# Eight residual sublayers: near-half variance on VectorE, a smaller first wait, and a last half by single tiles

### What is the reference?

```python
x = x + _layernorm(_L0_attn_ref(_layernorm(x), ...))    # windowed attention with a global query
x = x + _layernorm(_L0_ffn_ref(_layernorm(x), ...))     # ternary weights, gelu
x = x + _layernorm(_L1_attn_ref(_layernorm(x), ...))    # state space scan
x = x + _layernorm(_L1_ffn_ref(_layernorm(x), ...))     # channel mix
x = x + _layernorm(_L2_attn_ref(_layernorm(x), ...))    # distance attention
x = x + _layernorm(_L2_ffn_ref(_layernorm(x), ...))     # channel mix
x = x + _layernorm(_L3_attn_ref(_layernorm(x), ...))    # angular attention
x = x + _layernorm(_L3_ffn_ref(_layernorm(x), ...))     # spiking MLP

def _L3_ffn_ref(x, W_fc, W_proj):                       # W_fc: 256 -> 1024, W_proj: 1024 -> 256
    y = jnp.square(jax.nn.relu(x @ W_fc.T)) @ W_proj.T
    ...                                                 # five steps of a threshold on y, spikes counted
```

### What does the change do?

At the seams after every sublayer but the second, the near half's variance of the new x is made by VectorE: four fused operations of one column each and one limit, ahead of the add; GpSimd keeps the two roots, and the far half as it was. In the first sublayer, three of the small loads (head16, bv, bo) go to a semaphore of their own, which is waited for where they are used. In the last sublayer, a step of the second half takes two slices of the hidden layer for one tile in place of one slice for two tiles, so tile 2 is summed in the first four of its eight steps and tile 3 in the last four.

```diff
 ...
     def vector_seam(self, eng, n, h, source, made):
 
         self.open_seam(eng, n, h, source, made)
+        if h == 0:
+            self.near_variance(eng, n)
         self.add_normed(eng, n, h)
+
+    def near_variance(self, eng, n):
+
+        steps = 3 * n * HALVES
+        eng.wait_ge(self.rstd_ready[0], n * HALVES + 1)
+        eng.wait_ge(self.cov_ready, steps + 3)
+        if n:
+            eng.wait_ge(self.grow_step, steps)
+        for t in tiles_of(0):
+            self.nc.vector.scalar_tensor_tensor(self.grown[:, t:t + 1], self.moments[0][:, t, 1:2], self.rstd[0][:, t:t + 1],
+                                                self.cross[:, t:t + 1], ALU.mult, ALU.add).then_inc(self.grow_step, 1)
+        eng.wait_ge(self.grow_step, steps + 2)
+        eng.wait_ge(self.x_var_ready, n * HALVES + 1)
+        for t in tiles_of(0):
+            self.nc.vector.scalar_tensor_tensor(self.x_var[:, t:t + 1], self.grown[:, t:t + 1], self.rstd[0][:, t:t + 1],
+                                                self.x_var[:, t:t + 1], ALU.mult, ALU.add).then_inc(
+                                                    (self.grow_step, self.x_var_ready)[t], 1)
+        eng.wait_ge(self.grow_step, steps + 3)
+        eng.wait_ge(self.x_var_ready, n * HALVES + 2)
+        part = slice(0, 2)
+        self.nc.vector.tensor_scalar(self.var[1][:, part], self.x_var[:, part], EPS, None,
+                                     ALU.max).then_inc(self.var_ready[1], 1)
 
     def invert_root(self, eng, n, side, h):
 
 ...
     def gpsimd_seam(self, eng, n):
         for h in range(HALVES):
             self.invert_root(eng, n, 0, h)
-            if n == 0 and h == 0:
-                eng.wait_ge(self.x_var_ready, 1)
-            self.next_variance(eng, n, h)
+            if h or n == 1:
+                eng.wait_ge(self.x_var_ready, n * HALVES + h + 1)
+                self.next_variance(eng, n, h)
             self.invert_root(eng, n + 1, 1, h)
 
     def keep_warm(self, count, bank):
 ...
             for par in range(2):
                 ve.tensor_scalar(bkz[:, par, :], w["bk"][:, :], w["pairs"][:, par:par + 1], None,
                                  ALU.mult).then_inc(const, 1)
+            eng.wait_ge(core.small_loaded, 48)
             first_query()
             core.tern.vector_bias(eng, 0, w, w["bo"][0:1, 0:E])
             core.tern.vector_abs(eng, 0)
 ...
             for owner, names in EARLY_SMALL:
                 for name in names:
                     tile, src = core.weights[owner]["loads"][name]
-                    eng.dma_start(tile, src).then_inc(core.weights[owner]["sem"], 16)
+                    later = owner == 0 and name in USED_LATER
+                    eng.dma_start(tile, src).then_inc(core.small_loaded if later else core.weights[owner]["sem"], 16)
             for h in range(HALVES):
                 core.copy_turned(eng, n, h)
             eng.wait_ge(w["sem"], w["count"])
 ...
             eng.wait_ge(gx_psum, 2)
             sc_e.copy(gx[:, :, :], psG3).then_inc(gx_ready, 1)
             eng.wait_ge(ctxT_psum, 1)
+            eng.wait_ge(core.small_loaded, 48)
             for c in range(EC):
                 sc_e.activation(windows(ctxT[:, c, :])[:, :, 1:1 + WIN],
                                 psCT[:, c * E:(c + 1) * E].rearrange("p (w n) -> p w n", w=NW),
 ...
         counted = s.sem("counted")
         W1, W2 = w["W1"], w["W2"]
 
+        def step_of(k):
+
+            if k < FT:
+                return (k,), tiles_of(0)
+            j = k - FT
+            return (2 * (j % 4), 2 * (j % 4) + 1), (HALVES + j // 4,)
+
+        def step_tokens(k):
+            tiles = step_of(k)[1]
+            return slice(tiles[0] * P, (tiles[-1] + 1) * P)
+
         last_y = core.last_source
 
         @block.vector
 ...
                 for k in range(h * FT, (h + 1) * FT):
                     if k == 3:
                         core.norm_x_on_scalar(eng, n, 1)
-                    f = k % FT
                     eng.wait_ge(h_psum, k + 1)
                     if k >= 2:
                         eng.wait_ge(h_ready, k - 1)
                     nc.scalar.activation(h_relu[:, k % 2, :], psH[k % RING][:, 0:TH], ACT.Relu).then_inc(relu_ready, 1)
                     eng.wait_ge(relu_ready, k + 1)
-                    nc.scalar.activation(hidden[:, f, tokens_of(h)], h_relu[:, k % 2, :], ACT.Square).then_inc(h_ready, 1)
+                    fs = step_of(k)[0]
+                    nc.scalar.activation(hidden[:, fs[0]:fs[-1] + 1, step_tokens(k)],
+                                         h_relu[:, k % 2, :].rearrange("p (f n) -> p f n", f=len(fs)),
+                                         ACT.Square).then_inc(h_ready, 1)
 
         @block.tensor
         def _(eng):
             def first_product(k):
-                h, f = divmod(k, FT)
+                fs = step_of(k)[0]
+                at = step_tokens(k)
+                width = at.stop - at.start
                 if k == 2:
                     eng.wait_ge(core.centred_ready, n * TT)
                 if k >= RING:
                     eng.wait_ge(relu_ready, k - RING + 1)
-                for c in range(EC):
-                    mm = nc.tensor.matmul(psH[k % RING][:, 0:TH], W1[:, c, f * P:(f + 1) * P],
-                                          xnT[:, c, 1 + h * TH:1 + (h + 1) * TH], start=c == 0, stop=c == EC - 1)
+                for i, f in enumerate(fs):
+                    for c in range(EC):
+                        mm = nc.tensor.matmul(psH[k % RING][:, i * width:(i + 1) * width], W1[:, c, f * P:(f + 1) * P],
+                                              xnT[:, c, 1 + at.start:1 + at.stop], start=c == 0, stop=c == EC - 1)
                 mm.then_inc(h_psum, 1)
 
-            def second_product(k, tiles):
-                f = k % FT
+            def second_product(k):
+                fs, tiles = step_of(k)
                 eng.wait_ge(h_ready, k + 1)
                 for t in tiles:
-                    mm = nc.tensor.matmul(psO[t][:, 0:E], hidden[:, f, t * P:(t + 1) * P], W2[:, f, :],
-                                          start=f == 0, stop=f == FT - 1)
-                    if f == FT - 1:
+                    for f in fs:
+                        mm = nc.tensor.matmul(psO[t][:, 0:E], hidden[:, f, t * P:(t + 1) * P], W2[:, f, :],
+                                              start=f == 0, stop=f == FT - 1)
+                    if fs[-1] == FT - 1:
                         mm.then_inc(o_psum, 1)
 
             eng.wait_ge(w["sem"], w["count"])
 ...
                 for k in range(h * FT, (h + 1) * FT):
                     first_product(k)
                     if k >= AHEAD:
-                        second_product(k - AHEAD, tiles_of((k - AHEAD) // FT))
+                        second_product(k - AHEAD)
                     if k == FT - 2:
                         core.turn(eng, n, 1)
-            for t in tiles_of(1):
-                for k in range(STEPS - AHEAD, STEPS):
-                    second_product(k, (t,))
+            for k in range(STEPS - AHEAD, STEPS):
+                second_product(k)
 
 
 HS = 8
 ...
      ("tri", "flat", (P, P)), ("rest", "flat", (P, P)), ("ones", "flat", (P, P))],
     [("W1", "mat", (E, FF)), ("W2", "mat", (FF, E))],
 ]
-EARLY_SMALL = [(0, ("bq", "bk", "head16", "pairs", "bv", "bo")), (1, ("b1", "b2"))]
+EARLY_SMALL = [(0, ("bq", "bk", "pairs", "head16", "bv", "bo")), (1, ("b1", "b2"))]
+USED_LATER = ("head16", "bv", "bo")
 ARENA = (6200, 4640)
 SUBLAYERS = [windowed_attention, gelu_mlp, state_space, rwkv_mix, distance_attention, rwkv_mix, angular_attention, spiking_mlp]
 
 ...
                 loads[name] = (tile[0:1, 0:E], src[0:1, 0:E]) if name in ("bo", "b2") else (tile, src)
                 w[name] = tile
             assert at <= ARENA[k % 2], (k, at)
-            w["loads"], w["sem"], w["count"] = loads, core.sem(f"weights{k}_loaded"), 16 * (len(loads) - (k < 2))
+            w["loads"], w["sem"], w["count"] = loads, core.sem(f"weights{k}_loaded"), 16 * (len(loads) - (0 if k > 1 else 1 if k else 4))
             weights.append(w)
 
         core.tern = TernaryWeights(core, weights[1])
```

More of the change, by code:

```diff
@@ L79, in __init__ @@
         self.Wo_loaded = self.sem("Wo_loaded")
+        self.small_loaded = self.sem("small_loaded")
         self.norm_steps = 0
```

### Where does the old version spend its time?

How to read it: one execution, slowest core, us unless ns; L and a number is a source line. 1 busy time by engine, 2 the same in 40 slices (tenths; PEclk the granted TensorE clock), 3 DMA queues, 4 the chain that set the end, 5 groups by cost and what they waited for, 6 DMA issues and landing times.

```text
span 342.4 us, 6193 instructions; the slowest of 8 cores (337.6 to 342.4 us)
## 1 busy us (share of the span) xinstructions
PE 304.2 (89%) x2394; PEld 231.6 (68%) x2394; DVE 224.5 (66%) x546; ACT 166.7 (49%) x321; POOL 126.7 (37%) x176
## 2 busy tenths in 40 slices
PE   3699989999999999999988977788999999999980
PEld 2458879885467879977765644367746668878870
DVE  5189865849888887585926889845937774330546
ACT  1256259739352145308744475948547341355430
POOL 2400060370883545523350022343324997334001
PEclk9999899999999999999999999899969999999997
DMA  6620009230000000001330000001742000000001
GB/s 146 211 85 2 3 0 303 68 94 0 0 4 2 0 2 2 2 2 51 98 94 0 2 0 2 3 0 13 260 143 104 2 1 0 2 0 0 2 15 46
DMA packets 13889, 15.09 MB, mean 44 GB/s; under 512 B 3490, under 2 KB 12708, under 8 KB 13604
## 3 DMA queue, kind: packets, MB, share of 16 engines
q1 hardware_dynamic: 12704, 14.41, 13.8%
q10 hardware_dynamic: 1156, 0.29, 0.4%
HBM read 14.17 MB, written 0.52 MB: 43 GB/s over the span
## 4 chain that ended last, share of the span: by engine, by line
PE 46%; POOL 15%; ACT 12%; issue 11%; DVE 11%; DMA 2%; ACTq 1%; POOLq 0%; DVEq 0%
PE bank L2438 5%; POOL l_Bt L1363 4%; PE bank L1066 4%; PE bank L2483 4%; PE bank L1074 4%; ACT l_wts L2005 3%; POOL l_tot L1350 2%; DMA arena<-l_bo_dram 2%; DVE l_wts L1899 2%; PE bank L2134 2%; PE bank L2059 2%; PE bank L262 2%; PE bank L283 2%; PE bank L2463 2%; POOL l_wts L1959 1%
## 5 line engine op out<-in xcount | busy, mean ns | idle before, releaser
L248 POOL TENSOR_TENSOR y_rstd<-y_var,minus_half 128x2 f32<-128x2 f32 x14 | 10.5, 751 | 91.0 <-DVE y_var L110 91.0
L1899 DVE TENSOR_SCALAR l_wts<-bank,l_k_norm 128x256 f32<-128x256 f32 (+2 forms) x72 | 31.0, 507 | 5.6 <-PE bank L2111 5.6
L262 PE MATMUL bank<-ident 128*128 128x128 f32 x154 | 22.9, 291 | 7.5 <-DMA ident<-ident_dram 5.7
L1534 PEld LDWEIGHTS bank<-l_Ct,l_Bt 64*128 64x128 f32 x448 | 25.7, 188 | 4.2 <-issue 2.4
L262 PEld LDWEIGHTS bank<-ident 128*128 128x128 f32 x154 | 20.2, 199 | 10.0 <-DMA ident<-ident_dram 5.7
L1534 PE MATMUL bank<-l_Ct,l_Bt 64*128 64x64 f32 x448 | 26.7, 273 | 0.0
L1959 POOL TENSOR_SCALAR_AFFINE_SELECT l_wts<-l_wts 128x512 f32<-128x512 f32 (+1 forms) x11 | 9.1, 848 | 38.1 <-ACT l_wts L2005 34.5
L1488 PE MATMUL bank<-xnT,arena 128*128 128x512 f32 x48 | 21.5, 596 | 0.0
L2359 POOL TENSOR_TENSOR l_kv_lo<-l_kv,l_kv_hi 128x1024 fp32r<-128x1024 f32 x7 | 16.8, 2394 | 11.1 <-ACT l_kv_hi L2395 11.0
L1363 POOL TENSOR_TENSOR l_Bt<-l_Bt,l_tot 128x512 f32<-128x512 f32 x12 | 13.5, 1121 | 18.3 <-PE bank L1534 18.3
L98 DVE BATCH_NORM_STATS2 y_stats<-bank 128x6 f32<-128x256 f32 x20 | 8.1, 426 | 17.3 <-PE bank L2483 10.1
(11 more groups left out here) (286 smaller groups left out, 780.3 us busy)
## 6 DMA issues: line engine op xcount, KB each, us to landing
arena<-l_W_dram SPq DMA_DIRECT2D x4, 1024.0 KB, 8.7
arena<-l_W_in_dram SPq DMA_DIRECT2D x1, 2056.0 KB, 10.2
arena<-l_W_V_dram SPq DMA_DIRECT2D x1, 1024.0 KB, 6.9
arena<-l_W_O_dram SPq DMA_DIRECT2D x1, 1024.0 KB, 9.1
arena<-l_Wq_dram SPq DMA_DIRECT2D x2, 256.0 KB, 3.2
arena<-l_Wk_dram SPq DMA_DIRECT2D x2, 256.0 KB, 3.5
arena<-l_Wv_dram SPq DMA_DIRECT2D x2, 256.0 KB, 4.2
arena<-l_Wo_dram SPq DMA_DIRECT2D x2, 256.0 KB, 5.5
```

The costliest lines, as they stand in the source:

```text
L262: self.nc.tensor.matmul(self.bank[bank][:, 0:P], self.ident[:, :], self.ident[:, :], start=True, stop=True)
L1534: mm = te.matmul(level_banks[i % 3][b][:, to:to + DS], Bt[r, p, q * P:(q + 1) * P], late[r], start=True, stop=True, skip_group_check=True)
L1899: ins = ve.tensor_scalar(wts[:, (2 * f + par) % GROUPS, k, at:at + width], core.bank[score_bank[m]][:, at - base:at - base + width], k_nor ...
```

### How fast was the old version?

| | |
|---|---|
| median of three runs | 344.16 us |
| profiled execution | 344.17 us |
| span of its slowest core | 342.4 us |
| TensorE busy | 304.2 us (89%) |
| VectorE busy | 224.5 us (66%) |
| ScalarE busy | 166.7 us (49%) |
| GpSimd busy | 126.7 us (37%) |
| chain that ended last | PE 46%, POOL 15%, ACT 12%, issue 11%, DVE 11%, DMA 2% |

### What did the forecast say?

The prediction took start, seams and tail as the path that sets the end, with near halves on the chain of waits in five seams: 344.2 - 2.0 - 3.6 - 2.4 = 336.2 us, range 333.5 to 339.5.

### Did it help?

The edit saved 1.4% of the run time.

The changed kernel took 339.6 to 340.4 us against 344.0 to 344.2 us before: ratio 0.986, 95% interval 0.983 to 0.989, so 4.8 us less by the ratio (the runs listed here lie 4.2 us apart, 344.1 and 339.9 us on average). The forecast was 336.2 us, 8 us less, with a range that ended at 339.5. (The ratio leaves out executions in which one die ran at a lower clock.) The profiled execution took 339.74 us, its slowest core 338.0 us.

What follows compares the result with a forecast made beforehand.

Steps and rivals of the forecast that it cites:

- the tail: End of the last sublayer: tile 2 counted while TensorE works on tile 3, 2.9 us gained, 2.4 counted after slower narrow products.
- the seams: Between sublayers: near half's second root earlier by 0.7 to 1.0 us per seam, about 4.1 in all, 3.6 counted.
- the start: First sublayer: TensorE's first queries begin earlier once the last small load leaves their wait, 2.0 us counted.
- The wait of 2.35 us: Kernel start: turned input copied by 10.02 us, queries begin at 12.41, released by the load of bo.
- that risk: Kernel start: the large matrices may land later than the copied input, so 2.0 us counted instead of 2.35.
- from the covariance term to the second near root 0.77 us: Seam after distance attention: VectorE's operations about 0.7 us plus 0.07 to reach GpSimd, second root 0.7 us earlier.
- The add was to start 0.3 us later: Seam, near half: VectorE's add of x starts 0.3 us later, a delay hidden by the second root.
- far halves that become the later ones: Seams: far halves may come to end later than near ones, so 3.6 us counted instead of about 4.1.
- The chain of waits: Seams: it runs through five near halves, so their gains count; in the sixth TensorE is still projecting.
- the prediction's strongest way to a slower time: Tail: narrow products cost a full 0.21 us load each, losing up to 6.9 us; 348 us if start and seams are held.

### Why was the prediction wrong?

The kernel became 4.8 us faster by the ratio (0.986, interval 0.983 to 0.989), not 8. Three runs with one part of the change each, or two, divide this. With only the last half of the last sublayer by single tiles (the tail) the kernel took 2.6 us less (ratio 0.9925, 0.9901 to 0.9949). With only the near half's variance moved to VectorE (the seams) it took 2.1 us less (0.9938, 0.9907 to 0.9969). With the smaller first wait (the start) beside the tail it took no less than with the tail alone (0.9929, 0.9908 to 0.9949), so the start is nothing measurable. The steps that failed are the start, on which 2.0 us were counted, and the seams, on which 3.6 us were counted. The main cause is in the seams: the way from the first near root to the second got shorter by 0.1 to 0.4 us and not by 0.7 to 1.0, and the far half came 0.3 to 1.1 us later. What the seams did give came almost all through TensorE's clock, in one place, by a way that the prediction did not have.

**The start: the first queries, which waited for the last small load, were to begin 2.0 us earlier.** The wait of 2.35 us was read from the slowest core, which started its queries at 12.41 us; its seven sisters started at 10.53 to 11.78 us (median of all eight 10.95), five of them released by the copied input and not by a load. After the change the earliest began at 10.58 us, released by the copied input itself, so the median core had well under 1 us to win. And taking small loads out of the wait only showed the next load: with the smaller wait alone, two cores still began at 12.41 and 12.53 us, released by the last large matrix. The prediction named that risk, but took 0.35 us off for it; it was the whole term.

**The seams: from the covariance term to the second near root 0.77 us, and so 0.7 us less.** In the seam after the distance attention it took 1.18 us in the changed kernel, 0.31 us less than before. A pair of one-column operations took 0.35 us, not 0.25, which is 0.2 us for the two pairs. Another 0.2 us are the pauses between the operations that wait for each other, 0.09, 0.03 and 0.11 us, a term that the sum lacked. And the second root, which now runs beside VectorE's add, took 0.89 us instead of 0.71. So 0.1 to 0.4 us per seam are left where 0.7 to 1.0 were counted. The Trainium skill, in "SBUF — State Buffer", section "Who interferes with whom", says that a VectorE instruction with two SBUF inputs contends with a GpSimd instruction that reads SBUF. The trace agrees: beside the add, which reads two SBUF tensors, the second root took 0.88 to 0.90 us in all six seams. The first root took 0.69 to 0.72 us in the four of them whose covariance reads PSUM and one SBUF tensor, and 0.86 us after the two channel mixes, where both inputs of the covariance are in SBUF.

**The add was to start 0.3 us later, which the second root hides.** It started 0.6 us later, and 1.0 us later after the two channel mixes, by the distance from the first near root. The near half does not see it, as its second root ends no earlier than the add. But VectorE takes up the far half's statistics behind that add, so the far half's second root came 0.3 to 1.1 us later in every changed seam. After sublayer 4 that put the far half on the chain that ended last. On the slowest core before, the near roots stood on it, and on the slowest core after, the far roots (the near ones there begin at 165.08 and 167.19 us):

```profile
166.92 0.87 POOL y_rstd L248
169.49 0.72 POOL x_rstd L248
```

```profile
170.14 0.86 POOL y_rstd L273
172.73 0.71 POOL x_rstd L273
```

From the seam after sublayer 1 to the seam after sublayer 6 the median core took 200.65 us before and 200.56 us after. For far halves that become the later ones the prediction had taken 0.5 us off in all.

**The chain of waits was to run through five of the near halves, all but the last.** It ran through four at most. After the third sublayer TensorE was itself the last: its projection, then idle turns that keep it busy, then the turns of x, with no root on the way. The chain of waits of the changed kernel (start us, us, what) has the same three pieces as the one before:

```profile
147.13 4.58 PE bank L1672 x20
151.72 1.56 PE bank L287 x14
153.28 0.53 PE bank L308 x4
```

And in the seam after sublayer 6 a wait for weights lay just behind the root. On the slowest core the angular attention's first product began at 248.62 us, released by a load (chain of waits):

```profile
240.66 7.92 DMA arena<-l_ones_dram
248.62 1.47 PE bank L2473 x8
```

**What the prediction lacked: the clock.** After the sixth sublayer TensorE's granted clock fell to 1.2 GHz, half of its other level, for 6.83 us on seven of eight cores before, and for 3.41 us on all eight after. What that is worth can be seen with the seams unchanged: among the 32 cores of the four kernels that leave the near variance on GpSimd, the seven with the short stretch took 1.7 us less from the first near root of that seam to the first of the next. With 0.27 us that the near half still won in that seam (5.47 us to 5.20 us from the first near root to the first projection), that is the seams' 2 us. That the clock has the value is shown by a run too: with three more idle turns of the identity in that seam, and everything else as before, the stretch was gone on all eight cores, 3.4 us less lay between the same two roots, and the kernel took 0.9914 of the time (0.9885 to 0.9943). The Trainium skill, in "TensorE: Matmul & The Clock Gate", section "What's actually happening", puts it as "the default state is throttled, and activity releases the throttle"; the run with more idle turns agrees, with a granted clock of 1.00 where 0.74 had stood.

That the earlier projection is what halves the stretch in the changed kernel is an inference, though a close one, as no run moved the projection alone. In the seven kernels whose clock fell there, TensorE had begun its first projection at most 0.39 us before the fall on each of the 26 cores with the long stretch, on two of them only after it, and at least 0.46 us before it on each of the 30 with the short one. In the changed kernel without any idle turns in that seam (ratio 0.9882) seven cores kept the short stretch; on the eighth a load held the projection back by 0.4 us, and it had the long one, with the same early roots.

**What held: the tail.** Expected were 2.9 us less 0.5, measured 2.64 from the copy of the far half to the last add. The narrow products cost little: a step of the second half took 1.75 us (second products at 317.78 and 319.53 us), before 1.72 us, so all eight steps lost about 0.3 us. A full load of 0.21 us for each narrow product, the prediction's strongest way to a slower time, would have shown as 0.86 us a step. The clock has no part in this gain: in both kernels it stayed at its full level from 305 us on until TensorE's last product, on every core.

### What carries over to other kernels?

A wait read from the slowest core of one execution may be that core's luck: look at the same row on all cores before its length goes into a sum, and ask what ends the wait next. An operation moved from an idle engine onto the busy one has two prices, its own length there with the pauses around it, and the delay of all that stands behind it, here the far half. Where a granted clock below 1.0 stands in a stretch between two stages, price it first: here three idle turns at the right place gave 3 us, and rearranged arithmetic in six seams 2 us, most of it through the same clock.

### What did the runs show of the hardware that was not expected?

- Two one-column operations back to back took 0.35 us on VectorE; a limit on two columns at once took 0.17 us.
- The same root on the same 128x2 took 0.70 us or 0.89 us, by what VectorE did beside it.
- The granted clock fell on the slowest core before at 249.27 us although TensorE had paused for at most 0.77 us at a time in the 10 us before.
- A change of 0.27 us in when TensorE resumed went with 3.41 us less at half clock on seven of eight cores.
